# Two layers merged at every wait: per-engine, per-turn orders, turns written out

## What was changed

Yield points are put at every wait of both layers, and matmul bursts are split into parts (a half, a tile, four of W2's eight blocks). Each engine has its own order string, for the first stretch and for each of the three turns. The hardware loop becomes a Python loop, so each turn is code of its own with a constant batch number. The modulation columns (`c6col`) and gates (`gate1`) of layer 1 get a second buffer each, loaded two elements ahead. On GpSimd the multiplication for `gbias` goes ahead of layer 1's first root.

```diff
-BOTH = "1110011111011100000111010101010101010101011010110101"
-FIRST = "01" * 22
+FIRST = {"tensor": "00000000000000000000000000001100...", "vector": "1001...", "scalar": "1000...", "pool": "0000..."}
+SECOND = {
+    "tensor": "1111111111100100100100000000110001000111110101111111111101000111001111111111111111111101010010100010"
+              "100100111100001000111011100110011110101110",
...
+}
+BOTH = (SECOND, THIRD, FOURTH)
...
-        gate1 = sb("gate1", [P, 2, D])
-        c6col = sb("c6col", [P, 6, DC])
+        gate1s = sb("gate1", [P, 2, 2, D])
+        c6cols = sb("c6col", [P, 2, 6, DC])
...
         def load1(sp, b):
+            if b >= 2:
+                sp.wait_ge(y_set, b - 1)
...
         def layer1_tensor(pe, b):
-            yield
             pe.wait_ge(xh_set, 2 * b + 1)
             transposed32(pe, "xT", xh, b)
-            yield
-
+
+            yield
             l1.wait_read(pe, "xT", b)
-            qkv(pe, 0, b)
-            qkv(pe, 1, b)
-            yield
-            qkv(pe, 2, b)
+            yield from qkv(pe, 0, b)
+            yield
+            yield from qkv(pe, 1, b)
...
             for n, (g, kp) in enumerate(SETS):
                 for a in range(2):
+                    if n or a:
+                        yield
                     scores(g, kp, a, 0)
+                    yield
                     scores(g, kp, a, 1)
                     if n:
+                        yield
                         values(n - 1, a)
-                yield
...
         def scales(v, seq, r_, umax_, c, a_, dq_, inv_, qs_):
             seq.did(v.tensor_tensor(a_, umax_, r_, ALU.mult))
+            yield
             seq.wait()
...
             load1(sp, 0)
+            load1(sp, 1)
             sp.wait_ge(x2_set, T)
             load_x(sp, 1)
             load_mod(sp, 1)
-            with sp.Fori(0, B - 2) as b:
+            for b in range(0, B - 2):
                 sp.wait_ge(x2_set, T * b + 2 * T)
                 load_x(sp, b + 2)
                 load_mod(sp, b + 2)
                 store(sp, b)
-                load1(sp, b + 1)
+                load1(sp, b + 2)
...
-            with pe.Fori(0, B - 1) as b:
-                in_turn(layer0_tensor(pe, b + 1), layer1_tensor(pe, b), order=BOTH)
+            for b in range(0, B - 1):
+                in_turn(layer0_tensor(pe, b + 1), layer1_tensor(pe, b), order=BOTH[b]["tensor"])
             in_turn(layer1_tensor(pe, B - 1))
```

More of the change, by code:

```diff
@@ L859, in layer0_tensor @@
                 job = f"oT{i}"
+                if i:
+                    yield
                 l0.wait_free(pe, job, b)
@@ L866, in layer0_tensor @@
             yield
-            yield
-            transposed_q(pe, "qTo", 3, b)
+            yield from transposed_q(pe, "qTo", 3, b)
             yield
@@ L872, in layer0_tensor @@
             for i in range(2):
+                if i:
+                    yield
                 token_major(pe, f"ao{i}", wq["wo"], qT[:, 0, :, :], (2 * i, 2 * i + 1), b)
             yield
-            yield
-            yield
-            transposed_q(pe, "qTm", 4, b)
+            yield from transposed_q(pe, "qTm", 4, b)
             yield
@@ L894, in layer0_tensor @@
                     for job in (f"g{t + 1}a", f"u{t + 1}a", f"g{t + 1}b"):
+                        yield
                         hidden(pe, job, t + 1, b)
+            for t in range(T - 2, T):
                 yield
-            for t in range(T - 2, T):
                 hidden_T(pe, t, b)
+                yield
                 mlp_out(pe, t, b)
-                yield
         def hidden(pe, job, t, b):
@@ L952, in qkv @@
             for at, to in ((0, pair(job)[:, 0, :]), (2 * D, pair(job)[:, 1, 0:D])):
+                if at:
+                    yield
                 for c in range(DC):
@@ L981, in layer1_tensor @@
             l1.wait_read(pe, "xT", b)
-            qkv(pe, 0, b)
-            qkv(pe, 1, b)
+            yield from qkv(pe, 0, b)
             yield
-            qkv(pe, 2, b)
+            yield from qkv(pe, 1, b)
             yield
-            qkv(pe, 3, b)
+            yield from qkv(pe, 2, b)
             yield
-            yield
+            yield from qkv(pe, 3, b)
             yield
@@ L1044, in layer1_tensor @@
                 for a in range(2):
+                    if n or a:
+                        yield
                     scores(g, kp, a, 0)
+                    yield
                     scores(g, kp, a, 1)
                     if n:
+                        yield
                         values(n - 1, a)
+            for a in range(2):
                 yield
-            for a in range(2):
                 values(len(SETS) - 1, a)
+            yield
             lo.wait_read(pe, f"o{GROUPS - 1}", b)
@@ L1069, in layer1_tensor @@
             for t in range(T):
+                if t:
+                    yield
                 for c in range(DC):
@@ L1085, in layer1_tensor @@
                     f = 2 * i + a
+                    if a:
+                        yield
                     for c in range(DC):
@@ L1152, in centred @@
         def centred(v, seq, src, scale_row, k, b):
-            statistics(v, seq, src, bn, mv, mv_set)
+            yield from statistics(v, seq, src, bn, mv, mv_set)
+            yield
             v.wait_ge(mv_set, 2 * b + k + 1)
@@ L1178, in quantise @@
                 seq.did(v.tensor_tensor(u, mx[:, :, :], over_tiles(nw[NORM_OF[n]][:, :]), ALU.mult))
+                yield
                 seq.wait()
             seq.did(v.tensor_reduce(umax[:, :], u, AX.X, ALU.max, apply_absolute_value=True))
+            yield
             seq.wait()
             v.wait_ge(r_set, 3 * b + k + 1)
-            scales(v, seq, r[:, :], umax[:, :], None, small[:, 0, :], dq[:, n, :], small[:, 2, :], qs[:, :])
+            yield from scales(v, seq, r[:, :], umax[:, :], None, small[:, 0, :], dq[:, n, :], small[:, 2, :], qs[:, :])
             v.nop().then_inc(dq_set, 1)
@@ L1194, in layer0_vector @@
             v.wait_ge(x_in, 16 * b + 16)
-            centred(v, seq, xin, m(SC_MSA), 0, b)
+            yield from centred(v, seq, xin, m(SC_MSA), 0, b)
             yield
@@ L1200, in layer0_vector @@
             v.wait_ge(mx_set, 2 * T * b + T)
-            quantise(v, seq, 0, 0, b)
+            yield from quantise(v, seq, 0, 0, b)
             yield
-            quantise(v, seq, 1, 0, b)
+            yield from quantise(v, seq, 1, 0, b)
+            yield
             take_qT(v, "qT0", 0, b)
             yield
-            quantise(v, seq, 2, 0, b)
+            yield from quantise(v, seq, 2, 0, b)
+            yield
             take_qT(v, "qT1", 1, b)
@@ L1259, in layer0_vector @@
             l0.wait_read(v, "oT1", b)
-            quantise(v, seq, 3, 1, b)
+            yield from quantise(v, seq, 3, 1, b)
             yield
             take_qT(v, "qTo", 0, b)
+            yield
             v.wait_ge(dq_set, 5 * b + 4)
@@ L1280, in layer0_vector @@
             seq.did(v.tensor_tensor(xin[:, :, :], xin[:, :, :], U[:, 0, :, :], ALU.add))
+            yield
             seq.wait()
-            centred(v, seq, xin, m(SC_MLP), 1, b)
+            yield from centred(v, seq, xin, m(SC_MLP), 1, b)
             yield
@@ L1336, in quantise_hidden @@
             seq.did(v.tensor_reduce(col[0], uh, AX.X, ALU.max, apply_absolute_value=True))
+            yield
             seq.wait()
             v.wait_ge(rh_set, T * b + t + 1)
-            scales(v, seq, col[8], col[0], small[:, 1, t:t + 1], col[1], col[2], col[3], col[4])
+            yield from scales(v, seq, col[8], col[0], small[:, 1, t:t + 1], col[1], col[2], col[3], col[4])
             v.tensor_scalar(uh, uh, col[4], ROUND32, ALU.mult, ALU.add).then_inc(roundh_set, 1)
             seq.did(v.tensor_scalar(col[10], col[2], WM["wm2"], None, ALU.mult))
-            seq.wait()
         def take_hT(v, t, b):
@@ L1412, in layer1_vector @@
             v.wait_ge(x2_set, T * b + T)
-            statistics(v, seq, x2, bn1, mv1, mv1_set)
+            yield from statistics(v, seq, x2, bn1, mv1, mv1_set)
             yield
@@ L1467, in layer1_vector @@
             yield
-            residual(v, "wo", 0, x2b_set, x3, x3_set, b)
+            yield from residual(v, "wo", 0, x2b_set, x3, x3_set, b)
+            yield
             v.wait_ge(x3_set, b + 1)
-            statistics(v, seq, x3, bn1, mv1, mv1_set)
+            yield from statistics(v, seq, x3, bn1, mv1, mv1_set)
             yield
@@ L1476, in layer1_vector @@
             modulated(v, seq, "x2T", SC_MLP, S_MLP, b)
-            for _i in range(8):
-                yield
-            residual(v, "w2", 1, x3b_set, x3, y_set, b)
+            yield
+            yield from residual(v, "w2", 1, x3b_set, x3, y_set, b)
             assert seq.count == DVE_L1, seq.count
@@ L1504, in vectors_vector @@
             yield
-            yield
             v.wait_ge(ccT_psum, 1)
```

(51 more changed lines are left out.)

228 lines of the change are left out of this document (134 added, 94 removed).

## The computation

```python
# layer 0 (per batch element; bitlinear = rms-normalise, quantise to int8, ternary matmul)
mx = layernorm(x) * (1 + sc_msa) + s_msa
i, f, g = bitlinear(mx, wi), sigmoid(bitlinear(mx, wf)), bitlinear(mx, wg)
o = scan(h_t = f_t * h_{t-1} + silu(i_t) * (1 - f_t))
x = x + g_msa * bitlinear(rmsnorm(o) * silu(g), wo)
gate, y = split(bitlinear(layernorm(x) * (1 + sc_mlp) + s_mlp, wm1))     # 2 x 1024
x = x + g_mlp * bitlinear(silu(gate) * y, wm2)
# layer 1
q, k, v = (layernorm(x) * (1 + sc_msa) + sh_msa) @ (Wq, Wk, Wv) + biases
y = softmax((q / 16) k^T) v                                              # 16 heads of 16
x = x + g_msa * (y @ Wo + bo)
x = x + g_mlp * (gelu((layernorm(x) * (1 + sc_mlp) + sh_mlp) @ W1 + b1) @ W2 + b2)
```

## Baseline

| | before |
|---|---|
| time, median of 3 runs | 809.5 us (807.94 to 809.79) |
| the profiled execution: its time, its span | 805.27 us, 803.5 us |
| TensorE matmul (PE), busy | 496.4 us (62%) |
| VectorE (DVE), busy | 493.6 us (61%) |
| ScalarE (ACT), busy | 329.9 us (41%) |
| GpSimd (POOL), busy | 188.6 us (23%) |
| chain of waits, by share of the span | PE 34%, DVE 25%, issue 15%, ACT 10%, POOL 5% |
| instructions counted | 9256 |

### One profiled run, no edit

The page is one execution under the profiler, slowest core; times in us unless marked ns, Lnnn a source line. Parts: engine busy times, 40 slices in busy tenths (PEclk is TensorE's granted clock), DMA queues, the critical chain, the costliest instruction groups (busy, mean ns, idle before and its releaser), DMA issues.

```text
span 803.5 us, 9256 instructions
## 1 busy us (share of the span) xinstructions
PE 496.4 (62%) x2758; PEld 268.2 (33%) x2770; DVE 493.6 (61%) x1120; ACT 329.9 (41%) x499; POOL 188.6 (23%) x229
## 2 busy tenths in 40 slices
PE   2221231664767758846777588466775894778486
PEld 1221120132431233724412337243123363512336
DVE  2788868785874687558646875587477754601401
ACT  3974052210458624104596241045862510388120
POOL 2120422444202125333011253330111523000100
PEclk9999975775879999969799999697998997779789
DMA  9971502003000000030000000300000001000000
GB/s 354 406 241 53 179 0 80 2 0 80 1 2 1 1 1 1 2 107 1 2 1 1 0 1 2 106 1 2 1 1 0 1 1 39 0 2 1 0 1 26
DMA packets 23964, 34.18 MB, mean 43 GB/s; under 512 B 8545, under 2 KB 20442, under 8 KB 23650
## 3 DMA queue, kind: packets, MB, share of 16 engines
q1 hardware_dynamic: 23864, 33.43, 12.3%
q10 hardware_dynamic: 42, 0.01, 0.0%
HBM read 31.29 MB, written 2.15 MB: 42 GB/s over the span
## 4 chain that ended last, share of the span: by engine, by line
PE 34%; DVE 25%; issue 15%; ACT 10%; POOL 5%; SPq 1%; DVEq 0%; DMA 0%; POOLq 0%; ACTq 0%; PEldq 0%
PE banks L1087 7%; ACT Pr L1647 6%; PE banks L954 5%; PE banks L1034 4%; PE banks L1096 3%; PE banks L908 3%; PE banks L1071 2%; DVE umax L1180 2%; PE banks L1022 2%; PE banks L825 2%; PE banks L935 2%; PE banks L945 1%; DVE bn L1144 1%; DVE U L1186 1%; DVE mx L1166 1%
## 5 line engine op out<-in xcount | busy, mean ns | idle before, releaser
L1647 ACT ACTIVATE Pr<-banks 128x1024 f32<-128x1024 f32 x128 | 120.7, 1031 | 24.6 <-PE banks L1022 24.4
L1022 PE MATMUL banks<-Qst,Kst 64*128 64x512 f16 x256 | 51.6, 426 | 42.0 <-ACT Pr L1647 30.9
L1034 PE MATMUL banks<-Pr,Va 128*32 128x512 f32 x512 | 72.9, 655 | 0.0
L1524 ACT ACTIVATE junk<-mx 128x256 bf16<-128x256 f32 x48 | 19.4, 404 | 112.2 <-DVE mx L1166 106.3
L1087 PE MATMUL banks<-xT,W 128*128 128x512 f32 x128 | 61.0, 630 | 4.2 <-DVE xT L1370 4.2
L1454 DVE COPY Kst<-banks 128x512 f32<-128x512 f32 x16 | 11.0, 688 | 81.8 <-PE banks L1034 81.8
L1096 PE MATMUL banks<-W,Pr 128*128 128x256 f32 x256 | 57.0, 380 | 1.4 <-issue 1.4
L954 PE MATMUL banks<-Wqkv,xT 128*128 128x512 f32 (+1 forms) x128 | 52.2, 571 | 9.2 <-DVE xT L1370 7.8
L908 PE MATMUL banks<-wm_q,qT 128*128 128x512 bf16 x120 | 39.9, 455 | 27.7 <-DVE qT L1190 16.3
L1758 POOL TENSOR_TENSOR Z<-Z,n_nm 128x1024 f32<-128x1024 f32 x16 | 37.7, 2354 | 67.2 <-DVE Z L1330 67.2
L1096 PEld LDWEIGHTS banks<-W,Pr 128*128 128x128 f32 x256 | 47.9, 190 | 8.4 <-issue 2.2
(11 more groups left out here) (229 smaller groups left out, 1083.4 us busy)
## 6 DMA issues: line engine op xcount, KB each, us to landing
big<-in_L_cond_wa SPq DMA_DIRECT2D x6, 1536.0 KB, 20.1
mod<-params_scratch SPq DMA_DIRECT2D x4, 768.0 KB, 5.0
Pr<-in_L_cond_wm SPq DMA_DIRECT2D x1, 2048.0 KB, 16.5
xin<-in_x SPq DMA_DIRECT2D x4, 512.0 KB, 4.4
W<-in_L_cond_W SPq DMA_DIRECT2D x2, 1024.0 KB, 9.2
out<-x SPq DMA_DIRECT2D x4, 512.0 KB
stage<-in_L_cond_wa SPq DMA_DIRECT2D x1, 1792.0 KB, 7.3
stage<-in_L_cond_wa SPq DMA_DIRECT2D x1, 1536.0 KB, 12.7
```

The costliest lines, as they stand in the source:

```text
L1022: last = pe.matmul(pair(job)[:, e, :], Kst[rows, GH // 2 * g + p, k * P:(k + 1) * P], Qst[rows, GH // 2 * g + p, :], start=True, stop=True)
L1034: last = pe.matmul(obank[2 * DH * j:2 * DH * (j + 1), :], Va[:, 2 * kp + a, GH * g + j, :], Pr[:, n % 2, 2 * a + j // 2, j % 2, :], start= ...
L1647: act.activation(Pr[:, n % 2, j, :, :], pair(job), ACT.Exp).then_inc(l1.freed(job), 1)
```

## Forecast, written ahead of the run

No engine is full; one chain hopping between engines was taken to bound a turn. 809.5 - 39 (gaps) - 18 (turn's ends) - 15 (inside the turn) = 737.5 us, predicted as 738, 8 times in 10 between 700 and 775.

## Measured

The kernel now needs 6.3% less time.

The kernel after takes 756.75 us, median of 4 runs (755.78 to 757.51), against 808.72 us for the kernel before (806.26 to 809.79, 4 runs): a ratio of 0.9365, 95% interval 0.9336 to 0.9394. Its profiled execution has a span of 755.7 us, 47.8 us less than before.

The account below looks back on a forecast made before the run.

Parts of the forecast that it names:

- the small gaps: Issue gaps between steps inside a turn; constants instead of a loop register save about 13 us a turn, 39 in three.
- the turn's ends: Hidden layer's drain and next statistics' start, 20.2 us a turn; yields at each wait save 6 each turn, 18 us.
- inside the turn: TensorE busy about 114 of a turn's 160.6 us; a finer order fills holes, 5 us a turn, 15 us.
- the second buffer, counted as none: Second buffer for the modulation columns, with the first turn: worth a few us at most, none counted.
- The way to slower: Fixed orders make an engine stand at late data while the other layer is ready: 20 us a turn, 830 us; slower 0.07.

## Looking back

### Why the prediction came out as it did

The sum was 737.5 us and the time is 756.75, inside the range of 700 to 775, on the right side; but its largest term was wrong and what it left out was large. That errors in both directions left the total in the range is luck, and no proof of the reasons.

**Main cause.** A turn runs layer 0 of one element beside layer 1 of another; "attention" is the stretch from layer 1's first modulated columns to its second, "last" the one from there to its result. The finer yields with their orders bring layer 0's gated hidden layer forward into the attention stretch of the same turn (in the second turn 24 instead of 12 of its 32 wide matmuls ahead of layer 1's second modulated columns) without making that stretch longer. What is left behind them runs with TensorE nearly full: 36.0 of 38.3 us busy, against 38.7 of 48.2. The last stretches of the three turns shrink by 33.7 us, of the 47.8 us by which the span fell. The orders and yields alone, with the hardware loop and one buffer as before, took 772.5 us against 808.2: 35.6 us of the 52. From there to the 756.75 us, writing the loop out cost 3.6 us and an order for each turn 8.0 (both with one buffer), and the second buffer gave 27.3.

How much of this is the place of the hidden layer and how much the finer steps is shown in part. With the hidden layer brought forward by the string alone at the coarse yields, the second turn's last stretch did fall from 48.2 to 41.3 us, but the attention stretches grew by more and the kernels took 834.8 and 864.2 us; only two such strings were run, and finer yields were not separated from orders of each engine's own. With the hidden layer held back at the fine yields the three attention stretches gave back only 1.7 us, so the work that they had taken over cost next to nothing there. That kernel's 836.2 us are no price of the place, since the held work was merged in another way and the mean granted clock of its second turn's last stretch was 0.84 of full speed against 1.00 in the kernel before.

The Trainium skill, "Perfetto Trace Analysis", section "Optimization Strategy", says of kernels whose most-contended engine changes over time that "performance may be improved by interleaving those regimes". The trace agrees: VectorE's busy time in the attention stretch of the second turn rises from 73.7 to 81.9 us and the stretch still falls from 103.1 to 100.2.

**Step that failed: the small gaps, 39 us.** The prediction took the issue time on the chain of waits (13% of a turn against 2.6% where the batch number is a constant) and counted all of the difference as time. Writing the loops out, and nothing else, took 804.9 us against 808.2: 3 us. Issue on the chain fell from 15% to 5% of the span and in a turn from 25.5% to 4.8%, so the gaps did go, and other engines' work took their place on the chain. In the opposite direction, the new order in a register loop had 31.7% issue in a turn and was 36 us faster than before. Nor was all issue time in which no other engine's work was awaited: at the turn's end the chain's issue rows of 8.07, 2.79 and 9.32 us are GpSimd waiting for VectorE (8.11, 2.82 and 9.00 us on the timeline). A share of the chain is not what is saved when a link goes.

**Step that was mis-sized: the turn's ends, 18 us.** The prediction saw the hidden layer's drain and the next start at 20.2 us a turn, and expected 6 us of them back in each turn. The drain is part of the last stretch, and that stretch and the way behind it, from the result to the next turn's first columns, gave 33.7 + 4.0 = 37.7 us, 12.6 a turn. It was the right place, read from the right rows, but with no reason for the size; TensorE's 9.5 us without a matmul in that stretch would have given one.

**Step that was mis-sized: inside the turn, 15 us.** The prediction expected a finer order to fill TensorE's holes for 5 us a turn. The attention stretches gave 5.5 us in all three. Their gain is not in time but in what they took over.

**Step that failed: the second buffer, counted as none.** The prediction held the second buffer for layer 1's modulation columns and gates to be worth a few us at most. With one buffer and everything else as in the kernel after it takes 784.1 us, 27.3 more. The multiplication for `gbias` had gone ahead of the root on GpSimd, so one late load held root, VectorE and TensorE in a row; with the root first and still one buffer the time is 768.8 us. The remaining 12.0 us are not taken apart: VectorE then waits 4.2, 4.7 and 2.8 us for the load at the turn starts, and two buffers with the root first were not run. The prediction priced the buffer against the old order, where the load was covered but for a few us: there the way was 26.3 us in three turns, after 22.3. The Trainium skill, "TensorE: Matmul & The Clock Gate", section "Architectural detail: the array is 16× 32×32, not 1× 128×128", calls GpSimd's queue a strict first-in, first-out one for each of its cores. The trace of the kernel with one buffer agrees: the root's first instruction, whose input was ready at 485.9 us, starts at 495.8, right behind the 10.55 us stand and the multiplication.

**The way to slower.** An engine standing at a part of one layer while the other is ready, 20 us a turn and 830 us in all, did not happen with the orders of the change. A loss of that size did come with the two strings moved by hand at coarse yields: attention stretches 18.5 and 25.7 us longer a turn, 834.8 and 864.2 us. In the trace of the first, layer 1's second transposes are done at 470.4 us, and VectorE writes the columns at 488.2, behind whole tiles of layer 0 in its queue.

### What to carry to other kernels

Cut a repeating turn at moments that both traces have, and ask of each stretch which engine is full and which has room; the gain here was work moved out of a stretch that it made longer into one with room, in pieces small enough that the other layer's steps did not have to queue behind them. Do not add up a kind of link along the chain of waits as if it were time: look on the timeline at what the engine waited for, and take that kind away alone, once, before pricing it. When an order is changed, price the buffers and the first instruction of each queue against the new order, since a load that was covered may now hold a whole row of engines.

### What the runs showed of the hardware beyond that

Writing three turns out as code did not make the instruction queues busier: they moved 0.57 MB (0.41 + 0.16) in 45 packets against 0.73 MB (0.52 + 0.21) in 58 with the loop, and the profile counts 8,138 instructions against 9,256. The same two sizes stand in the two kernels with one order and one buffer, of which one has the loop. At the two places where the loop of the kernel before jumps back, VectorE stood 2.45 and 2.47 us ahead of its first instruction of the next turn; with the loop written out it did not. With that one order and one buffer, the register loop was still 3.6 us faster (769.64 to 773.75 us against 775.64 to 777.54); no run here shows why.
